# A mixture-of-experts stage: two of the eight shared-expert units moved from before the expert blocks to behind them

## The chip, the cores and the metric

One Trainium2 chip; the kernel runs on one of its cores. The metric is the device time of one launch in microseconds, the median of several runs.

## What is computed

A chain of eight residual layers over x of 4 x 512 tokens with 256 channels, each `x = x + layer(layernorm(x))`: attention and feed-forward layers in turn. The change lies in the sixth, a mixture of experts with a shared expert:

```
logits = x @ w_router.T                        # 8 experts
probs = softmax(logits); weight, idx = top_k(probs, 2); weight = weight / sum(weight)
for the two experts e of each token:
    moe_out += weight[e] * (square(relu(x @ w1[e].T)) @ w2[e].T)     # hidden width 256
shared_out = square(relu(x @ ws1.T)) @ ws2.T                         # hidden width 512
return shared_out + moe_out
```

All of it is in float32 here.

## The kernel before

The eight layers are eight stages that run one after the other, with a barrier of all engines between them. x stays in SBUF as `x_sb` (128 partitions x 16 token tiles x 256). The sixth stage is `relu_experts_stage`; it uses two helper classes, `Router` and `Slots`. Each engine has its own program, written out by hand in the order in which it is to run, and the programs meet at semaphores.

**Router.** DVE normalises the rows (`kept_rows`), PE turns them (`xT`: channels by tokens) and multiplies by the router's weights, DVE and ACT make softmax and the two best.

**Slots.** Tokens are sorted by expert into blocks of 256 rows that each belong to one expert. There are K = 23 blocks, enough for any split of the 4096 choices. DVE works out the slot of every choice (`vector_places`) and writes the rows to send into `out_rows`. POOL sends them to DRAM with 32 indirect DMAs (`pool_send`, L1892), each for 128 rows, into `xs_rows`. SP waits for all 32 and then fetches block after block (`sync_tokens`, L1835):

```
sp.wait_ge(self.scattered, 2 * self.T * 16)
for i in range(2):
    self.sync_tokens(sp, 0, i)
```

For a block PE turns its rows (`tensor_turn`, L1935), DVE copies them to `xT_block` (L2263), PE makes the first products (`up`, L2170), ACT the relu (`gate`, L2204), DVE the square (`product`, L2260), PE the second products (`down`, L2181), and ACT scales the result by the router's weight (`out`, L2213). Two buffers of everything alternate, and most of the 23 blocks run in a loop of the engines' own. POOL returns each block with two indirect DMAs to `y_rows` (`pool_return`, L1905). When all have landed, SP fetches `y_rows` with eight DMAs of 512 KB (`sync_collect`, L1879), in pairs for the four batches, and DVE adds each to `x_sb` (`vector_collect`, L2069).

**The shared expert.** It runs in eight units, of one batch (512 tokens) and one half of the hidden width each: `i, b = divmod(u, B)`. `shared_first(u)` makes the hidden rows in PSUM banks 0 and 1 (L2139; 4 products in the program, each of which the trace shows as two f32 passes, so 8 in a row), ACT makes the relu (L2198), DVE the square (L2238), `shared_second(u)` makes the output in banks 4 to 7 (L2150), and DVE adds it to `x_sb` (L2248). The first unit's first products stand before the ranks of the slots; the other units follow when the experts of the blocks are known, each unit's first products ahead of the second products of the unit before. Then PE waits until all is added, and the blocks begin:

```
for u in range(UNITS):
    if u + 1 < UNITS:
        shared_first(u + 1)
    shared_second(u)
pe.wait_ge(shared_done, UNITS * TT)
```

The semaphore counts that the change names: `relu_ready` and `y_ready` both start at 2, so K + 2 means that ACT has done the last relu, or the last scaled output, of the blocks. `shared_done` counts the adds of L2248, four per unit.

Of the kernel before, what the change touches and what calls it, by code (L numbers as in the profile page):

```python
# [24 lines left out]
TT = S // P  # L25
# [1741 lines left out]
class Slots:  # L1767
# [14 lines left out]
    K = (2 * T * P + E * (N - 1)) // N  # L1782
# [291 lines left out]
def relu_experts_stage(core):  # L2074
# [5 lines left out]
    nc, dram = core.nc, core.dram  # L2080
    FT = 2
    UNITS = 2 * B
    with Stage(core, "l2f") as st:
        router = Router(st, "l2f_router")
        slots = Slots(st, router, scaled=False)
        K, N = slots.K, slots.N
# [6 lines left out]
        shared_down, shared_done = st.sem("shared_down"), st.sem("shared_done")  # L2093
        w1_in, w2_in = [st.sem(f"w1_in{i}") for i in range(2)], [st.sem(f"w2_in{i}") for i in range(2)]
        up_full, relu_ready, hidden_ready, down_full = (
            st.sem(n) for n in ("up_full", "relu_ready", "hidden_ready", "down_full"))
# [28 lines left out]
        @block.tensor  # L2125
        def _(pe):
            ps = core.ps
            pe.sem_inc(down_full, 2)
            router.tensor(pe)
            pe.wait_ge(shared_in, 32)  # L2130

            def shared_first(u):
                i, b = divmod(u, B)
                for f in range(FT):
                    n = u * FT + f
                    if n >= 2:
                        pe.wait_ge(shared_relu, n - 1)
                    for c in range(DC):
                        last = nc.tensor.matmul(ps[:, n % 2, :], ws1[:, i, c, f * P:(f + 1) * P], router.xT[:, b, c, :],  # L2139
                                                start=(c == 0), stop=(c == DC - 1))  # L2140
                    last.then_inc(shared_up, 1)

            def shared_second(u):
                i, b = divmod(u, B)
                pe.wait_ge(shared_hidden, (u + 1) * FT)
                for j in range(TT):
                    if u:
                        pe.wait_ge(shared_done, (u - 1) * TT + j + 1)
                    for f in range(FT):
                        last = nc.tensor.matmul(ps[:, 4 + j, 0:D], hT[:, u % 2, f, j * P:(j + 1) * P], ws2[:, i, f, :],  # L2150
                                                start=(f == 0), stop=(f == FT - 1))
                    last.then_inc(shared_down, 1)

            shared_first(0)
            slots.tensor_ranks(pe)
            pe.wait_ge(slots.experts_known, 1)
            for u in range(UNITS):
                if u + 1 < UNITS:
                    shared_first(u + 1)
                shared_second(u)  # L2160
            pe.wait_ge(shared_done, UNITS * TT)

            def up(r, i):
                k = r * 2 + i
                pe.wait_ge(w1_in[i], (r + 1) * 16)
                pe.wait_ge(slots.xT_ready, k + 1)
                pe.wait_ge(relu_ready, k + 1)
                for f in range(FT):
                    for c in range(DC):
                        last = nc.tensor.matmul(ps[:, i, f * N:(f + 1) * N], w1[:, i, c, f * P:(f + 1) * P],  # L2170
                                                slots.xT[:, i, c, :], start=(c == 0), stop=(c == DC - 1))
                last.then_inc(up_full, 1)

            def down(r, i):
                k = r * 2 + i
                pe.wait_ge(w2_in[i], (r + 1) * 16)
                pe.wait_ge(hidden_ready, k + 1 + 2)
                pe.wait_ge(slots.y_ready, k + 1)
                for j in range(2):
                    for f in range(FT):  # L2180
                        last = nc.tensor.matmul(ps[:, 4 + i, j * D:(j + 1) * D], hT_b[:, i, f, j * P:(j + 1) * P],  # L2181
                                                w2[:, i, f, :], start=(f == 0), stop=(f == FT - 1))
                last.then_inc(down_full, 1)

            slots.tensor_blocks(pe, up, down)

        @block.scalar
        def _(act):
            act.sem_inc(slots.y_ready, 2)
            act.sem_inc(relu_ready, 2)  # L2190
            router.scalar(act)
            for u in range(UNITS):
                for f in range(FT):
                    n = u * FT + f
                    act.wait_ge(shared_up, n + 1)
                    if u >= 2:
                        act.wait_ge(shared_hidden, n - 3)
                    nc.scalar.activation(relu[:, u % 2, f, :], core.ps[:, n % 2, :], ACT.Relu).then_inc(shared_relu, 1)  # L2198

            def gate(r, i):  # L2200
                k = r * 2 + i
                act.wait_ge(up_full, k + 1)
                act.wait_ge(hidden_ready, k + 1)
                nc.scalar.activation(relu_b[:, i, :, :], core.ps[:, i, :].rearrange("p (f n) -> p f n", f=FT), ACT.Relu  # L2204
                                     ).then_inc(relu_ready, 1)

            def out(r, i, wait):
                act.wait_ge(down_full, r * 2 + i + 1 + 2)
                if wait:
                    act.wait_ge(slots.y_out[i], r * 32)  # L2210
                act.nop(nofuse=True)
                for j in range(2):
                    last = nc.scalar.activation(slots.y[:, i, j, :], core.ps[:, 4 + i, j * D:(j + 1) * D], ACT.Copy,  # L2213
                                                scale=slots.weight_of[:, bass.ds(r * 2 + i, 1), j])
                last.then_inc(slots.y_ready, 1)

            slots.scalar_blocks(act, gate, out)

        @block.vector
        def _(dve):  # L2220
            ps, V = core.ps, nc.vector
            dve.sem_inc(hidden_ready, 2)
            link = router.vector(dve)

            link(V.tensor_tensor(router.total[:], router.best[:, :, 0], router.best[:, :, 1], ALU.add))
            link(V.reciprocal(router.inv[:], router.total[:]))
            link(V.tensor_tensor(router.logits[:], router.chosen[:], router.probs[:, :, 0:8], ALU.mult))
            link(V.tensor_tensor(router.logits[:], router.logits[:],
                                 router.inv[:].unsqueeze(2).to_broadcast([P, B * TT, 8]), ALU.mult))
            slots.vector_places(dve, link, router.logits[:])  # L2230

            def square(u):
                for f in range(FT):
                    n = u * FT + f
                    dve.wait_ge(shared_relu, n + 1)
                    if u >= 2:
                        dve.wait_ge(shared_down, (u - 1) * TT)
                    V.tensor_tensor(hT[:, u % 2, f, :], relu[:, u % 2, f, :], relu[:, u % 2, f, :], ALU.mult  # L2238
                                    ).then_inc(shared_hidden, 1)

            def add(u):
                b = u % B
                for j in range(TT):
                    rows = core.x[:, b * TT + j, :]
                    dve.wait_ge(shared_down, u * TT + j + 1)
                    if u >= B:
                        dve.wait_ge(shared_done, (u - B) * TT + j + 1)
                    V.tensor_tensor(rows, rows, ps[:, 4 + j, 0:D], ALU.add).then_inc(shared_done, 1)  # L2248

            square(0)  # L2250
            for u in range(UNITS):
                if u + 1 < UNITS:
                    square(u + 1)
                add(u)

            def product(r, i):
                k = r * 2 + i
                dve.wait_ge(relu_ready, k + 1 + 2)
                dve.wait_ge(down_full, k + 1)
                V.tensor_tensor(hT_b[:, i, :, :], relu_b[:, i, :, :], relu_b[:, i, :, :], ALU.mult).then_inc(hidden_ready, 1)  # L2260

            def tokens(r, i):
                return V.tensor_copy(slots.xT[:, i, :, :], ps[:, 6 + i, :].rearrange("p (c n) -> p c n", c=DC))  # L2263

            slots.vector_blocks(dve, product, tokens)
            slots.vector_collect(dve)


class Places:
# [9 lines left out]
    K = (2 * T * P + E * (N - 1)) // N  # L2279
# [1135 lines left out]
```

## Time and profile before

| | us |
|---|---|
| median of 3 runs | 2109.5 (2107.59 to 2111.11) |
| the profiled execution, its own time | 2110.04 |
| its span, first to last instruction | 2108.2 |
| PE busy | 1659.6 (79%) |
| DVE busy | 1097.7 (52%) |
| ACT busy | 801.1 (38%) |
| POOL busy | 499.2 (24%) |
| sixth stage | 833.5 to 1063.2 |

The busy times are sums over all eight stages, which have different limits; for the change the rows of the sixth stage count. Since the stages are parted by barriers, what is saved in one is saved in the whole. The times below are microseconds from the start of the span.

### The profile page before, as it was taken

What the parts mean: (1) busy time and instruction counts of PE and PEld (TensorE: products, weight loads), DVE (VectorE), ACT (ScalarE), POOL (GpSimd) and SP (SyncE); (2) the same over time, 40 slices, a digit from 0 to 9 for tenths busy, and PEclk for the clock granted to TensorE, in tenths of its full rate; (3) what the DMA queues carried; (4) which work ended last, traced back from release to release, by engine and by line L of the source; (5) the groups of instructions that cost most, each with busy time, mean ns of one, the idle gap of its engine ahead of it and who ended that gap; (6) DMA issues with size and microseconds to landing.
All of it is one profiled execution on the core that took longest, in us unless ns stands there. A gap on an engine that the chain in (4) does not pass through costs nothing. (4 is left out here: it accounts for less than half of the span.)

```text
span 2108.2 us, 31233 instructions
## 1 busy us (share of the span) xinstructions
PE 1659.6 (79%) x10782; PEld 1101.9 (52%) x10782; DVE 1097.7 (52%) x2806; ACT 801.1 (38%) x1649; POOL 499.2 (24%) x534
## 2 busy tenths in 40 slices
PE   6999265756153698799649999998999984899995
PEld 2233155634121464567524674674674664688884
DVE  6442545444777533543267637637736636444443
ACT  3767001011030120113236736736736730455552
POOL 2000100000000310245430820720740532333321
PEclk9999685767585799699869999999999995899997
DMA  3000400010100701128650310320320213477775
GB/s 115 1 1 1 142 0 0 1 60 20 41 0 0 252 18 40 40 91 246 212 184 1 131 71 1 128 74 1 115 98 1 90 52 111 148 234 236 234 227 175
DMA packets 92878, 189.54 MB, mean 90 GB/s; under 512 B 10544, under 2 KB 56496, under 8 KB 92408
## 3 DMA queue, kind: packets, MB, share of 16 engines
q1 hardware_dynamic: 75384, 130.05, 19.0%
q0 software_dynamic: 17376, 57.98, 8.1%
q8 instruction: 67, 1.10, 0.2%
q14 instruction: 51, 0.42, 0.1%
HBM read 149.68 MB, written 44.40 MB: 92 GB/s over the span
## 5 line engine op out<-in xcount | busy, mean ns | idle before, releaser
L3158 ACT ACTIVATE l3x_prob<-l3x_biased,l3x_neg_max 128x512 f32<-128x512 f32 x256 | 183.6, 720 | 46.5 <-DVE l3x_neg_max L3251 46.5
L3251 DVE CUSTOM_DVE_ANT_0 l3x_biased<-ps,l3x_mask 128x512 f32<-128x512 f32 x256 | 172.8, 679 | 14.2 <-PE ps L3032 7.8
L2613 PE MATMUL ps<-l3f_x_hi,l3f_w 128*128 128x256 f16 x1012 | 172.1, 275 | 3.8 <-DVE l3f_x_lo L2740 2.4
L402 ACT ACTIVATE l0x_prob<-ps 128x1024 f32<-128x1024 f32 x128 | 122.6, 1027 | 79.7 <-PE ps L347 79.7
L3042 PE MATMUL ps<-ident,l3x_prob 128*128 128x128 f32 x1024 | 143.9, 285 | 0.0
L2613 PE MATMUL ps<-l3f_x_lo,l3f_w 128*128 128x256 f16 x506 | 139.1, 275 | 0.0
L3167 ACT ACTIVATE l3x_probT<-ps 128x512 f32<-128x512 f32 x192 | 112.4, 588 | 47.9 <-PE ps L3042 47.9
L3058 PE MATMUL ps<-l3x_probT,l3x_v 128*64 128x256 f32 x1024 | 124.6, 385 | 5.0 <-ACT l3x_probT L3167 5.0
L3042 PEld LDWEIGHTS ps<-ident,l3x_prob 128*128 128x128 f32 x1024 | 112.6, 143 | 27.1 <-issue 21.9
L2729 DVE TENSOR_TENSOR l3f_h<-l3f_silu,ps 128x256 f32<-128x256 f32 x115 | 48.4, 421 | 141.6 <-ACT l3f_silu L2678 141.6
L2613 PEld LDWEIGHTS ps<-l3f_x_hi,l3f_w 128*128 128x128 f16 x1012 | 99.8, 99 | 18.9 <-issue 4.3
L3029 PE MATMUL ps<-l3x_k_hi,l3x_q 128*128 128x512 f16 x256 | 80.0, 396 | 20.9 <-DVE l3x_neg_max L3251 20.9
L2627 PE MATMUL ps<-l3f_w,l3f_h_hi 128*128 128x256 f16 x552 | 96.2, 274 | 0.0
L3262 DVE COPY l3x_probT<-ps 128x512 f32<-128x512 f32 x64 | 44.2, 690 | 99.1 <-PE ps L3042 99.1
L3058 PEld LDWEIGHTS ps<-l3x_probT,l3x_v 128*64 128x64 f32 x1024 | 67.8, 136 | 47.3 <-issue 12.0
L2571 POOL DMA_INDIRECT y_rows<-l3f_y,l3f_y_no x46 | 45.5, 989 | 182.0 <-ACT l3f_y L2687 175.0
L2678 ACT ACTIVATE l3f_silu<-ps 128x256 f32<-128x256 f32 x138 | 52.8, 383 | 82.9 <-PE ps L2613 80.0
L2955 PE MATMUL ps<-l3x_x_hi,l3x_w 128*128 128x512 f16 x256 | 81.4, 379 | 0.0
L2798 POOL TENSOR_TENSOR l3x_raw_parts<-l3x_raw,l3x_raw_parts 128x1088 f16<-128x1088 f32 x32 | 72.2, 2256 | 2.7
L367 PE MATMUL ps<-l0x_prob,l0x_v 128*32 128x512 f32 x512 | 68.0, 604 | 3.0 <-DVE l0x_oT L456 2.5
L2627 PEld LDWEIGHTS ps<-l3f_w,l3f_h_hi 128*128 128x128 f16 x552 | 53.7, 97 | 17.8 <-issue 9.7
L2627 PE MATMUL ps<-l3f_w,l3f_h_lo 128*128 128x256 f16 x230 | 62.7, 273 | 0.0
(604 smaller groups left out, 3640.8 us busy)
## 6 DMA issues: line engine op xcount, KB each, us to landing
l3f_w<-l3f_parts SPq DMA_DIRECT2D x23, 1408.0 KB, 6.6
l3f_w<-l3f_parts SPq DMA_DIRECT2D x23, 768.0 KB, 6.4
l3x_raw<-in_l3f_weights POOLq DMA_DIRECT2D x32, 544.0 KB, 4.0
l3f_parts<-l3x_raw_parts POOLq DMA_DIRECT2D x32, 544.0 KB, 3.2
l2f_w<-in_l2f_w SPq DMA_DIRECT2D x46, 256.0 KB, 3.2
xs_rows<-in_blank_rows SPq DMA_DIRECT2D x1, 5934.0 KB, 25.4
l2f_xs<-xs_rows SPq DMA_DIRECT2D x23, 258.0 KB, 3.3
l0f_mask<-in_attention_mask SPq DMA_DIRECT2D x1, 4096.0 KB, 20.4
```

What stands on the lines that cost most here:

```text
L367: last = nc.tensor.matmul(ps[r:r + 32, AV_BANK, :], values[:, b % 2, j, 4 * g + head, :, :], probs[:, head, :], start=(j == 0 and at == 0) ...
L402: nc.scalar.activation(prob[:, n % KEPT, 2 * h:2 * h + 2, :], ps[:, bank:bank + 2, :], ACT.Sigmoid, scale=0.25).then_inc(prob_ready, 1)
L2613: last = nc.tensor.matmul(ps[:, f % RING, g * N:(g + 1) * N], w13[:, i, part, c * 2 * F + at:c * 2 * F + at + P], x[:, i, c, :], start=(n ...
L2627: last = nc.tensor.matmul(ps[:, 4 + i, j * D:(j + 1) * D], hT[0:m, i, f, j * P:(j + 1) * P], w2[0:m, i, part, f * D:(f + 1) * D], start=(n ...
L2798: G.tensor_tensor(lo, raw, hi, ALU.subtract).then_inc(self.lo_made, 1)
L2955: last = nc.tensor.matmul(out, a, b, start=(begin and n == 0), stop=(end and n == len(passes) - 1))
L3029: nc.tensor.matmul(ps[:, (u + i) % 3, :], q2[:, 2 * hp + i, tile], k_hi[:], start=True, stop=False)
L3042: last = nc.tensor.transpose(ps[:, turned_bank(unit), s * P:(s + 1) * P], prob[:, unit % 4, s * P:(s + 1) * P], core.ident[:])
L3058: last = nc.tensor.matmul(ps[rows, av_bank(group), 0:HALF].rearrange("p (j q) -> p j q", j=2), v[:, s, :], probT[:, group % 2, :, i, s * P ...
L3158: nc.scalar.activation(prob[:, unit % 4, :], biased[:, unit % 4, :], ACT.Exp, scale=-1.0, bias=neg_max[:, u // 4, u % 4:u % 4 + 1], accum_ ...
L3167: nc.scalar.activation(prob_slot(made), ps[:, turned_bank(made), :], ACT.Copy).then_inc(copied[0], 1)
L3251: V.tensor_tensor_reduce(out=biased[:, unit % 4, :], in0=ps[:, u % 3, :], in1=mask[:, u % 8 // 2, :], scale=-1.0, scalar=3.0e38, op0=ALU.a ...
```

## The change

Six of the eight units (`FRONT = 6`) stay where they were. The last two (second half of the hidden width, batches 2 and 3) stand behind the expert blocks on PE, ACT and DVE. On PE they wait for the last relu of the blocks, which frees banks 0 and 1, and then for the last scaled output, which frees banks 4 and 5. On DVE they stand ahead of the adds of the fetched rows, which wait for them. SP and POOL are unchanged; no DMA is added, removed or moved.

```diff
--- before.py
+++ after.py
@@ -2080,6 +2080,7 @@
     nc, dram = core.nc, core.dram
     FT = 2
     UNITS = 2 * B
+    FRONT = 6
     with Stage(core, "l2f") as st:
         router = Router(st, "l2f_router")
         slots = Slots(st, router, scaled=False)
@@ -2154,11 +2155,11 @@
             shared_first(0)
             slots.tensor_ranks(pe)
             pe.wait_ge(slots.experts_known, 1)
-            for u in range(UNITS):
-                if u + 1 < UNITS:
+            for u in range(FRONT):
+                if u + 1 < FRONT:
                     shared_first(u + 1)
                 shared_second(u)
-            pe.wait_ge(shared_done, UNITS * TT)
+            pe.wait_ge(shared_done, FRONT * TT)
 
             def up(r, i):
                 k = r * 2 + i
@@ -2183,19 +2184,30 @@
                 last.then_inc(down_full, 1)
 
             slots.tensor_blocks(pe, up, down)
+            pe.wait_ge(relu_ready, K + 2)
+            shared_first(FRONT)
+            pe.wait_ge(slots.y_ready, K + 2)
+            for u in range(FRONT, UNITS):
+                if u + 1 < UNITS:
+                    shared_first(u + 1)
+                shared_second(u)
 
         @block.scalar
         def _(act):
             act.sem_inc(slots.y_ready, 2)
             act.sem_inc(relu_ready, 2)
             router.scalar(act)
-            for u in range(UNITS):
+
+            def rectify(u):
                 for f in range(FT):
                     n = u * FT + f
                     act.wait_ge(shared_up, n + 1)
                     if u >= 2:
                         act.wait_ge(shared_hidden, n - 3)
                     nc.scalar.activation(relu[:, u % 2, f, :], core.ps[:, n % 2, :], ACT.Relu).then_inc(shared_relu, 1)
+
+            for u in range(FRONT):
+                rectify(u)
 
             def gate(r, i):
                 k = r * 2 + i
@@ -2215,6 +2227,8 @@
                 last.then_inc(slots.y_ready, 1)
 
             slots.scalar_blocks(act, gate, out)
+            for u in range(FRONT, UNITS):
+                rectify(u)
 
         @block.vector
         def _(dve):
@@ -2248,8 +2262,8 @@
                     V.tensor_tensor(rows, rows, ps[:, 4 + j, 0:D], ALU.add).then_inc(shared_done, 1)
 
             square(0)
-            for u in range(UNITS):
-                if u + 1 < UNITS:
+            for u in range(FRONT):
+                if u + 1 < FRONT:
                     square(u + 1)
                 add(u)
 
@@ -2263,6 +2277,12 @@
                 return V.tensor_copy(slots.xT[:, i, :, :], ps[:, 6 + i, :].rearrange("p (c n) -> p c n", c=DC))
 
             slots.vector_blocks(dve, product, tokens)
+            square(FRONT)
+            for u in range(FRONT, UNITS):
+                if u + 1 < UNITS:
+                    square(u + 1)
+                add(u)
+            dve.wait_ge(shared_done, UNITS * TT)
             slots.vector_collect(dve)
 
 
```

PE, where the blocks begin. In these rows `l2f_ws` are the shared expert's weights, `l2f_xs` the fetched rows of a block; x4 is the number of products. Before:

```order
L2150 MATMUL ps<-l2f_ws,l2f_hT_shared 128x256 x8
L2139 MATMUL ps<-l2f_xT,l2f_ws 128x512 x4
L2150 MATMUL ps<-l2f_ws,l2f_hT_shared 128x256 x8
L2139 MATMUL ps<-l2f_xT,l2f_ws 128x512 x4
L2150 MATMUL ps<-l2f_ws,l2f_hT_shared 128x256 x8
L2139 MATMUL ps<-l2f_xT,l2f_ws 128x512 x4
L2150 MATMUL ps<-l2f_ws,l2f_hT_shared 128x256 x16
L1935 MATMUL ps<-ident,l2f_xs 128x128 x4
L2170 MATMUL ps<-l2f_xT_block,l2f_w 128x256 x4
```

With the change (the lines' numbers are one higher):

```order
L2151 MATMUL ps<-l2f_ws,l2f_hT_shared 128x256 x8
L2140 MATMUL ps<-l2f_xT,l2f_ws 128x512 x4
L2151 MATMUL ps<-l2f_ws,l2f_hT_shared 128x256 x8
L2140 MATMUL ps<-l2f_xT,l2f_ws 128x512 x4
L2151 MATMUL ps<-l2f_ws,l2f_hT_shared 128x256 x16
L1935 MATMUL ps<-ident,l2f_xs 128x128 x4
L2171 MATMUL ps<-l2f_xT_block,l2f_w 128x256 x4
```

Two units, that is two groups of 4 first products and two of 8 second products, are gone from ahead of the first turn of fetched rows.

PE, from the last blocks to the end of the stage. Before:

```order
L2181 MATMUL ps<-l2f_w,l2f_hT 128x256 x4
L2170 MATMUL ps<-l2f_xT_block,l2f_w 128x256 x4
L2181 MATMUL ps<-l2f_w,l2f_hT 128x256 x8
L42 UNCONDITIONAL_BRANCH
L2947 UNCONDITIONAL_BRANCH
```

With the change:

```order
L2182 MATMUL ps<-l2f_w,l2f_hT 128x256 x4
L2171 MATMUL ps<-l2f_xT_block,l2f_w 128x256 x4
L2182 MATMUL ps<-l2f_w,l2f_hT 128x256 x8
L2140 MATMUL ps<-l2f_xT,l2f_ws 128x512 x8
L2151 MATMUL ps<-l2f_ws,l2f_hT_shared 128x256 x16
L42 UNCONDITIONAL_BRANCH
L2967 UNCONDITIONAL_BRANCH
```

The 8 first and 16 second products of the two units stand directly behind the last second products of the blocks.

DVE at the same place, with the change (L2252 is the square of a shared unit, L2262 its add, L2069 the add of fetched rows):

```order
L2045 COPY l2f_numbers_of<-l2f_xs 128x2
L2047 COPY l2f_weight_of<-l2f_xs 128x2
L2277 COPY l2f_xT_block<-ps 128x512
L2274 TENSOR_TENSOR l2f_hT<-l2f_relu 128x512
L2252 TENSOR_TENSOR l2f_hT_shared<-l2f_relu_shared 128x512 x4
L2262 TENSOR_TENSOR x_sb<-x_sb,ps 128x256 x8
L2069 TENSOR_TENSOR x_sb<-x_sb,l2f_y_in 128x1024 x8
L42 UNCONDITIONAL_BRANCH
```

The four shared squares and the eight adds of the two units stand between the last square of the blocks and the adds of the fetched rows; before, the fetched rows' adds came directly behind that square.

## Rows read from the trace of the kernel before

**Rows 1.** Stretches of stage six: length; busy PE, PEld, DVE, ACT, POOL; PEclk; DMA.

```profile
899.00:905.90 6.90, 6.90 (x25) 4.57 (x25) 2.98 (x6) 1.19 (x2) 5.38 (x6) 1.00 0.27 97
...
937.50:945.60 8.10, 5.32 (x28) 4.37 (x29) 2.31 (x8) 0.82 (x2) 0.00 (x0) 1.00 0.34 92
945.60:1033.70 88.10, 86.82 (x418) 69.94 (x417) 30.57 (x84) 29.96 (x63) 42.41 (x61) 1.00 0.80 240
...
1037.40:1050.50 13.10, 0.00 (x0) 0.00 (x0) 0.00 (x0) 0.84 (x2) 4.04 (x5) 0.61 0.43 144
1050.50:1063.20 12.70, 0.00 (x0) 0.00 (x0) 9.80 (x8) 0.00 (x0) 0.00 (x0) 0.50 0.70 223
```

**Rows 2.** Timeline, last shared units: start us, us, engine; in brackets idle before.

```profile
912.81 3.60 PE L2139 MATMUL ps<-l2f_xT,l2f_ws 128*128 128x512 f32 x8
...
919.70 3.60 PE L2139 MATMUL ps<-l2f_xT,l2f_ws 128*128 128x512 f32 x8
...
923.13 3.62 PE L2150 MATMUL ps<-l2f_ws,l2f_hT_shared 128*128 128x256 f32 x16
...
926.58 3.60 PE L2139 MATMUL ps<-l2f_xT,l2f_ws 128*128 128x512 f32 x8
...
934.76 2.32 PE L2150 MATMUL ps<-l2f_ws,l2f_hT_shared 128*128 128x256 f32 x10
...
937.60 0.66 PE L1935 MATMUL ps<-ident,l2f_xs 128*128 128x128 f32 x4 [0.51 <-DVE x_sb L2248]
```

**Rows 3.** POOL's last send, SP's fetch of rows, its us to landing.

```profile
922.70 1.07 POOL L1892 DMA_INDIRECT xs_rows<-l2f_out_rows,l2f_slot_no  x1 [0.30 <-issue]
...
925.50 0.89 SPq L1835 DMA_DIRECT2D l2f_xs<-xs_rows  x2
...
l2f_xs<-xs_rows SPq DMA_DIRECT2D x1, 258.0 KB, 2.9
```

**Rows 4.** An earlier PE wait: the burst behind it, and stretches around it.

```profile
887.18 5.13 PE L2150 MATMUL ps<-l2f_ws,l2f_hT_shared 128*128 128x256 f32 x16 [5.70 <-DVE l2f_hT_shared L2238]
...
884.00:886.00 2.00, 0.00 (x0) 0.00 (x0) 2.00 (x10) 0.00 (x0) 1.70 (x2) 1.00 0.37 132
...
888.00:889.00 1.00, 1.00 (x3) 0.78 (x3) 0.33 (x1) 0.00 (x0) 1.00 (x1) 0.50 0.00 0
...
890.00:891.00 1.00, 1.00 (x6) 0.90 (x5) 0.38 (x1) 0.00 (x0) 0.70 (x2) 0.96 0.07 25
```

**Rows 5.** Timeline, the start of the expert blocks.

```profile
939.23 1.97 PE L2170 MATMUL ps<-l2f_xT_block,l2f_w 128*128 128x256 f32 x8 [0.97 <-issue]
...
941.03 0.60 PE L1935 MATMUL ps<-ident,l2f_xs 128*128 128x128 f32 x4
...
942.61 0.69 DVE L2263 COPY l2f_xT_block<-ps 128x512 f32<-128x512 f32 x1
```

**Rows 6.** The start of the seventh stage, one stretch.

```profile
1072.80:1087.00 14.20, 7.25 (x20) 4.64 (x21) 9.84 (x21) 9.44 (x5) 7.24 (x2) 0.50 1.00 353
```

**Rows 7.** Timeline, end of the stage; then the fetches: count, KB each, us.

```profile
1033.71 3.62 PE L2181 MATMUL ps<-l2f_w,l2f_hT 128*128 128x256 f32 x16
...
1037.71 0.84 ACT L2213 ACTIVATE l2f_y<-ps,l2f_weight_of 128x256 f32<-128x256 f32 x2 [1.15 <-DMA y_rows<-l2f_y,l2f_row_no]
...
1042.13 0.96 POOL L1905 DMA_INDIRECT y_rows<-l2f_y,l2f_row_no  x1 [0.30 <-issue]
...
1050.54 2.48 DVE L2069 TENSOR_TENSOR x_sb<-x_sb,l2f_y_in 128x1024 f32<-128x1024 f32 x2 [15.31 <-DMA l2f_y_in<-y_rows]
...
1059.56 2.48 DVE L2069 TENSOR_TENSOR x_sb<-x_sb,l2f_y_in 128x1024 f32<-128x1024 f32 x2 [0.46 <-DMA l2f_y_in<-y_rows]
...
l2f_y_in<-y_rows SPq DMA_DIRECT2D x8, 512.0 KB, 7.9
```

**Rows 8.** Timeline, a POOL send beside a DVE square.

```profile
903.30 0.69 DVE L2238 TENSOR_TENSOR l2f_hT_shared<-l2f_relu_shared 128x512 f32<-128x512 f32 x1 [1.02 <-ACT l2f_relu_shared L2198]
903.41 1.41 POOL L1892 DMA_INDIRECT xs_rows<-l2f_out_rows,l2f_slot_no  x1 [0.30 <-issue]
```

## The prediction

> **What bounds the kernel now.** I read four views: busy time by stretch for the sixth stage, the timeline at the two seams that the change touches, the time of the row DMAs to landing, and the granted clock after an idle gap.
>
> The sixth stage fills 833.5 to 1063.2 us (the table above). The other stages execute the same instructions as before, so only this stage can give anything. It has three parts. While the shared expert runs, PE is busy without a gap (6.90 of 6.90 us) and POOL sends the token rows out beside it. While the expert blocks run, PE is busy 86.82 of 88.10 us. From 1037.4 on PE does nothing at all: POOL returns the last rows, they are fetched (0.70 DMA share in the last stretch), and DVE adds them up (9.80 of 12.70 us) [rows 1]. So PE work that needs none of these rows could lie in the last part for free, and in the first part it delays the blocks if their input is there. Two questions decide: how early is the blocks' input there, and does the moved work end before the fetched rows need DVE.
>
> **The front: two units leave.** The first products of three successive units start at 912.81, 919.70 and 926.58: 6.9 us a unit, and 13.77 for two. The last products end at 937.08 (934.76 + 2.32), and the first transpose of the blocks follows at 937.60, released by the last add [rows 2]. Two units fewer would put the first transpose at 923.83. But that transpose reads the first block of rows, and SP asks for it only once all 32 sends have landed: the last one is issued by POOL at 922.70, SP goes on at 925.50, and this one transfer takes 2.9 us to landing [rows 3]. 925.50 + 2.9 = 928.4. Neither POOL's sends nor SP's wait depend on the shared expert, whose first five unit periods are unchanged. So the blocks can start at 928.4, **9.2 us** earlier, and of the 13.77 us removed 4.6 turn into a PE wait for rows. PE's last product then ends at 923.3 and PE stands idle for 5.1 us.
>
> **What that idle gap costs.** There is a sister of it in this stage: PE waits 5.7 us up to 887.18, and the granted clock is 1.00 (2.4 GHz) until 886, 0.50 (1.2 GHz) from 888 to 889, and 0.96 after 890; the 16 products of that burst take 5.13 us, where the same 16 take 3.62 at full clock [rows 2, 4]. The new gap is nearly as long, so I expect the blocks to start at 1.2 GHz and to stay there about 3 us of work. At the start the blocks are a chain, not a full pipe: four transposes of 0.66 us, the DVE copies, 1.97 us of first products, relu, square, copy, next products [rows 5]. The transposes and the first products are on the chain; at half clock they take 0.66 + 1.97 = 2.6 us more. The second transposes (0.60) are hidden, since their copy waits for the square in front of it (942.61, against 941.63 for the transposes' end). I take **+2.6**. Bounds: 0 if the clock stays, as it does at 1.00 from 937.5 to 945.6 although PE is idle for 2.8 of 8.1 us; and +5.3 if the whole start runs at half clock, which doubles the 5.32 us of PE work there [rows 1], as it is 0.50 all the way from 1072.8 to 1087, where PE is busy 7.25 us in bursts, most of its instructions transposes [rows 6]. I stay between the ends because the burst at 887.18 is the nearest row.
>
> The Trainium skill speaks against the change here. "TensorE: Matmul & The Clock Gate", section "Why this matters for your kernels", says that an idle gap between matmul bursts puts the array back to its half clock; the trace agrees (0.50 behind the 5.7 us wait). Its Part 4 adds that transposes do not count as activity for that clock. By that, the four transposes would not help the clock up, and the sum would lean to +5.3 rather than +2.6; the trace is compatible with it but does not prove it.
>
> **The blocks themselves** keep their order and their 23 passes, and every DMA of SP and POOL stays where it was in its queue. Everything up to SP's fetch of the returned rows shifts by the same amount. Below I use the times of before for the tail and shift at the end.
>
> **The tail: two units arrive.** PE's last expert product ends at 1037.33 (1033.71 + 3.62). The new waits are for the last relu of the blocks, which PE's last expert products themselves needed, and, before the second unit, for ACT's last scaled output (1037.71 + 0.84 = 1038.55); that is asked for only half a unit after 1037.33, at 1040.8. So neither holds PE. ACT's first moved relu stands behind that output, and its bank is full only after half of the first products, at about 1039.05. The pair of units, from its first product to its last add, takes as long as from 919.70 to 937.6, without the half unit of second products in between that belongs to the unit before (923.13 to 926.58): 17.9 - 3.45 = 14.4 us [rows 2]. So the last add ends at 1037.33 + 14.4 = 1051.7. PE is never idle there, hence I keep full clock.
>
> DVE begins to add the fetched rows at 1050.54, 1.2 us before that. The four pairs of adds take 2.48 us each, and each starts only when its fetch has landed, the first at 1050.54, the last at 1059.56 [rows 7]. Started at 1051.7, the first three pairs run back to back until 1059.15, which is still before 1059.56. The last pair starts on time. **Cost 0**, as long as the last moved add ends before 1059.56 - 3 x 2.48 = 1052.1; the slack is 0.4 us. The cover is the fetch of 8 x 512 KB; past this point each us of delay would be paid in full.
>
> **DVE against POOL in the tail.** The moved squares now run on DVE while POOL still issues the last returns. In the front, a POOL issue that starts inside a square takes 1.41 us; an undisturbed one takes 0.96 [rows 7, 8]. In the tail, the squares of the first moved unit would lie at about 1039.9 and 1041.6, a relu behind their full banks (1039.05 and 1040.8), and POOL's last issue starts at 1042.13 [rows 7]. The returns gate SP's fetch, which is on the path. One hit is 0.45; I take **+0.3**, bounds 0 and 1.35 (three hits). "GPSIMD Engine Reference" in the Trainium skill, section 1, says that the two engines contend for SBUF in DVE instructions with two SBUF inputs, which the square is; the stretched row agrees.
>
> **The sum.** -9.2 + 2.6 + 0 + 0.3 = -6.3 us. The profiled execution took 2110.04 us (span 2108.2), so it would take 2103.7; the median of the runs is 0.5 lower, hence **2103.2 us**, 0.3% faster. About 0.2%, 4.2 us, is what a measurement can tell from no change.
>
> **The rivals.**
> The clock does not fall, or is back before the first products. For: the gap is shorter than its sister (5.1 against 5.7 us). Against: after 1037.3 the clock also fell quickly (0.61 on average up to 1050.5). Then -9.2 + 0.3 = -8.9: 2100.6 us. Chance 0.14.
>
> The clock stays at half through the whole start of the blocks: -9.2 + 5.3 + 0.3 = -3.6: 2105.9 us. For: the start is broken by DVE copies, as the bursts from 1072.8 are, which did not raise the clock [rows 6]. Against: the first products and the second transposes follow each other without a gap, as the products from 887.18 did. Chance 0.14. The Trainium skill's rule on transposes ("TensorE: Matmul & The Clock Gate", Part 4) points to this case.
>
> The tail is not covered, and the kernel is slower: the two units run at 1.2 GHz behind the blocks. Their place is between 1037.33 and the first fetched row; at half clock 13.77 us of PE work become 27.5, the last add ends at 1065.5 instead of 1051.7, the row adds at 1065.5 + 9.9 = 1075.4 instead of 1062.0: +13.4, and in sum +7.1: 2116.6 us. It decides from the point where the tail takes over 14.8 us, and outweighs the gain from 21.1 us on. For: the clock did fall at that seam. Against: it fell when PE had no work; now PE has work at once. Chance 0.07 for this, and 0.07 for a part of it (a late semaphore, code behind the loop that comes late), which leaves the time within 4.2 us of before.
>
> The change does not bring the blocks forward: the rows would have to land later than 928.4 by most of the 9.2 us. Against: SP asks for the rows at 925.50, right behind the last send [rows 3], and POOL's pace does not hang on the removed units. I fold this into the 0.07 just given.
>
> **How the numbers follow.** Forecast 0.58, full clock 0.14, half clock 0.14, slower 0.07, about the same 0.07. Faster by over 0.2%: 0.58 + 0.14 = 0.72. Within: 0.14 + 0.07 = 0.21. Slower: 0.07. The range takes in the first three cases with some 1.6 us of spread of the runs beyond the half clock case and 0.6 beyond the full clock case: 2100.0 to 2107.5; the POOL bound of 1.35 lies inside.
>
> **What the profile after would show.** Right: L1935's first transpose (the line of the first PE work of the blocks) about 9 us earlier than 937.60, behind a wait of some 5 us for the rows; a clock of 0.50 for 3 to 7 us around it; blocks as dense as before (PE busy 98 to 99% of them); the two units directly behind the last expert product at clock 1.00; the first row add straight behind the last moved add, the last one still waiting for its fetch. Wrong: a first transpose later than 930, a PE gap or half clock behind the blocks, row adds that no longer wait for their last fetch, or a fetch that is issued more than half a us later behind the last return.

## The result and the profile after

The change makes the kernel faster by 0.3%: the ratio of its time to that of the kernel before is 0.9971, with a 95% interval of 0.9962 to 0.9979. The medians are 2102.65 and 2108.62 us, of 15 runs each. One of the change's 15 runs took 4315.89 us, twice the others, and is not in the ratio; without it the median is 2102.5. The profiled execution took 2104.15 us; its span is 2102.3.

In the profiles the sixth stage starts at 833.52 us before and at 831.04 after, because the five stages ahead of it, in which nothing changed, came out 2.5 us shorter. So I compare times from the start of the stage, and its length up to the first work of the seventh stage: 229.8 us before and 223.0 after, a gain of 6.8. What lies outside the sixth stage is 1878.4 us before and 1879.3 after, and in the seven profiles of the experiments it lies between 1875.3 and 1880.9. This spread of 5.6 us is nearly as large as the gain, so single executions cannot be compared by their total times, and the stage is the better witness. Of the kernel before there is one profile only.

Busy time by stretch after, the counterparts of [rows 1] with the same columns:

```profile
896.60:903.50 6.90, 6.90 (x26) 4.57 (x25) 2.98 (x6) 1.19 (x2) 5.38 (x6) 1.00 0.27 97
921.10:924.40 3.30, 0.00 (x0) 0.00 (x0) 0.19 (x1) 0.00 (x0) 0.00 (x0) 1.00 0.49 147
924.40:935.90 11.50, 9.16 (x28) 7.02 (x29) 2.26 (x7) 0.83 (x2) 0.00 (x0) 0.55 0.34 95
935.90:1024.10 88.20, 86.97 (x419) 70.09 (x418) 30.53 (x84) 29.90 (x63) 42.32 (x61) 1.00 0.79 237
1027.90:1042.30 14.40, 13.95 (x49) 8.93 (x47) 6.04 (x12) 3.23 (x6) 4.44 (x5) 1.00 0.50 159
1042.30:1054.00 11.70, 0.00 (x0) 0.00 (x0) 9.81 (x9) 0.00 (x0) 0.00 (x0) 0.60 0.65 207
```

The front is as dense as before (6.90 of 6.90). Then comes a stretch that did not exist: from 921.1 to 924.4 PE does nothing. The start of the blocks, 8.1 us at clock 1.00 before, now takes 11.5 us at a mean clock of 0.55 (full speed is 1.00, 2.4 GHz; 0.50 is 1.2 GHz). The blocks are unchanged: 86.97 of 88.20 us. The tail, where PE had nothing to do for 13.1 us, holds 13.95 us of PE work at clock 1.00, and behind it DVE does its 9.81 us of row adds.

The timeline at the front seam, the counterpart of [rows 2, 3, 5]:

```profile
918.96 0.96 POOL L1892 DMA_INDIRECT xs_rows<-l2f_out_rows,l2f_slot_no  x1 [0.30 <-issue]
...
921.66 4.71 SPq L1835 DMA_DIRECT2D l2f_xs<-xs_rows  x3
...
924.48 0.63 PE L1935 MATMUL ps<-ident,l2f_xs 128*128 128x128 f32 x4 [3.64 <-DMA l2f_xs<-xs_rows]
...
926.07 3.75 PE L2171 MATMUL ps<-l2f_xT_block,l2f_w 128*128 128x256 f32 x8 [0.97 <-issue]
...
931.98 3.65 PE L2171 MATMUL ps<-l2f_xT_block,l2f_w 128*128 128x256 f32 x8 [1.30 <-DVE l2f_xT_block L2277]
...
937.88 1.99 PE L2171 MATMUL ps<-l2f_xT_block,l2f_w 128*128 128x256 f32 x8
```

POOL's last send ends at 919.92, SP fetches at 921.66, and the first transpose waits for these rows until 924.48. Counted from the stage's start that is 93.4 us instead of 104.1. The eight passes of first products take 3.75 us where they took 1.97, and those of the second block 3.65. The next ones, at 937.88, are back at 1.99. The four transposes at 924.48 still take 0.63 us, as long as at full clock. The granted clock (last but two in each row) tells why, as in [rows 4]:

```profile
922.00:924.00 2.00, 0.00 (x0) 0.00 (x0) 0.00 (x0) 0.00 (x0) 0.00 (x0) 1.00 0.59 165
...
926.00:928.00 2.00, 1.93 (x5) 1.60 (x6) 0.00 (x0) 0.00 (x0) 0.00 (x0) 0.50 0.40 117
932.00:934.00 2.00, 2.00 (x5) 1.64 (x6) 0.00 (x0) 0.00 (x0) 0.00 (x0) 0.50 0.44 104
...
935.00:936.00 1.00, 1.00 (x7) 0.80 (x7) 0.00 (x0) 0.33 (x1) 0.00 (x0) 0.82 0.72 238
```

The timeline at the tail seam, the counterpart of [rows 7, 8]:

```profile
1027.91 7.03 PE L2140 MATMUL ps<-l2f_xT,l2f_ws 128*128 128x512 f32 x16
1028.20 0.84 ACT L2225 ACTIVATE l2f_y<-ps,l2f_weight_of 128x256 f32<-128x256 f32 x2 [1.41 <-PE ps L2182]
...
1032.18 0.69 DVE L2252 TENSOR_TENSOR l2f_hT_shared<-l2f_relu_shared 128x512 f32<-128x512 f32 x1 [1.03 <-ACT l2f_relu_shared L2207]
...
1032.35 1.35 POOL L1905 DMA_INDIRECT y_rows<-l2f_y,l2f_row_no  x1 [0.31 <-issue]
...
1034.78 7.07 PE L2151 MATMUL ps<-l2f_ws,l2f_hT_shared 128*128 128x256 f32 x32
...
1035.18 7.92 SPq L1879 DMA_DIRECT2D l2f_y_in<-y_rows  x8
...
1041.89 0.42 DVE L2262 TENSOR_TENSOR x_sb<-x_sb,ps 128x256 f32<-128x256 f32 x1 [0.44 <-PE ps L2151]
1042.34 7.54 DVE L2069 TENSOR_TENSOR x_sb<-x_sb,l2f_y_in 128x1024 f32<-128x1024 f32 x6
1050.33 2.48 DVE L2069 TENSOR_TENSOR x_sb<-x_sb,l2f_y_in 128x1024 f32<-128x1024 f32 x2 [0.45 <-DMA l2f_y_in<-y_rows]
```

The shared products follow the last expert products without a gap (1027.91). ACT's last scaled output is ready at 1029.04, long before the second unit asks for it. The last shared add ends at 1042.31 and the row adds start at 1042.34, in one run of six; the last pair still waits 0.45 us for its fetch. So the end of the stage is set by the fetch, not by the moved work. One of POOL's four last issues took 1.35 us instead of 0.96: it started 0.17 us into a square of DVE.

Where the 6.8 us come from, in us from the stage's start, by the same rows in both profiles:

| | before | after | difference |
|---|---|---|---|
| last send ends | 90.25 | 88.88 | -1.4 |
| first transpose of the blocks | 104.08 | 93.44 | -10.6 |
| from there to the last expert product | 99.73 | 103.59 | +3.9 |
| from there to SP's fetch of the returned rows | 7.23 | 7.11 | -0.1 |
| from there to the seventh stage | 18.75 | 18.90 | +0.1 |

The -0.1 in the fourth row is a net of two terms: +0.39 for the stretched issue, and -0.53 because POOL turned to the last block's return 2.04 us behind the last expert product instead of 2.57 (its conversion of the row numbers, CAST L1900, starts at 1030.12 after and at 1039.90 before).

### The profile page after: what moved, and what is told of

Its sections match the earlier page's. It is cut to its first block and busy times, and to the rows that moved or that the text cites. A ratio compares the mean times of both kernels' runs of the same rounds, so it can differ in the third digit from the quotient of the medians.

```text
span 2102.3 us, 31232 instructions
## 1 busy us (share of the span) xinstructions
PE 1662.3 (79%) x10778; PEld 1103.9 (53%) x10782; DVE 1098.0 (52%) x2806; ACT 800.8 (38%) x1649; POOL 497.7 (24%) x534
## 5 line engine op out<-in xcount | busy, mean ns | idle before, releaser
L3271 DVE CUSTOM_DVE_ANT_0 l3x_biased<-ps,l3x_mask 128x512 f32<-128x512 f32 x256 | 173.0, 680 | 15.3 <-PE ps L3052 8.3
```

What stands on the lines that cost most here:

```text
L3271: V.tensor_tensor_reduce(out=biased[:, unit % 4, :], in0=ps[:, u % 3, :], in1=mask[:, u % 8 // 2, :], scale=-1.0, scalar=3.0e38, op0=ALU.a ...
```

## The experiments

Each kernel is the one with the change, but for the edit shown. The times are medians, beside runs of the kernel before on the same chip (2107.84 us for the first four, 2108.37 for the last three), of 5 to 11 runs each; the gap filled has 5 runs, one and a half units 6. The ratio is estimated from all the runs and need not be that of the medians: for one and a half units the medians give 0.9956. "Stage" is the length of the sixth stage in the one profile of each kernel.

| | median us | ratio to before (95%) | first transpose | blocks | last moved add | stage |
|---|---|---|---|---|---|---|
| before | | | 104.1 | 99.7 | | 229.8 |
| the change | 2102.65 | 0.9971 (0.9962 to 0.9979) | 93.4 | 103.6 | 211.3 | 223.0 |
| one unit moved | 2102.43 | 0.9974 (0.9964 to 0.9983) | 98.1 | 99.7 | 206.9 | 224.3 |
| gap filled, unused work | 2098.64 | 0.9964 (0.9951 to 0.9976) | 94.0 | 99.5 | 207.7 | 219.9 |
| one and a half units moved | 2098.47 | 0.9949 (0.9937 to 0.9961) | 94.7 | 100.2 | 206.9 | 219.9 |
| tail left out | 2102.25 | 0.9972 (0.9964 to 0.9981) | 93.3 | 102.4 | | 221.1 |
| three units moved | 2107.99 | 0.9992 (0.9977 to 1.0007) | 93.9 | 102.1 | 217.1 | 228.4 |
| tail longer by 3.44 us | 2104.37 | 0.9980 (0.9971 to 0.9990) | 93.7 | 103.2 | 214.5 | 225.8 |
| the change again | 2101.57 | 0.9970 (0.9956 to 0.9985) | 94.5 | 102.0 | 210.7 | 222.4 |

"Blocks" runs from the first transpose to the end of the last expert product; the other two columns count from the stage's start.

**One unit moved.**

```diff
-    FRONT = 6
+    FRONT = 7
```

> One unit behind the blocks instead of two. Theory (the gap in front of the blocks costs the clock): the blocks' first transpose comes 6.9 us earlier than in the kernel before, the rows are already there, PE has no gap and the granted clock stays at 1.00, so the whole 6.9 us arrive: about 2101.9 us, as good as the change or up to 1 us better, although only half as much work moved. Rival (the gap costs nothing much, only the rows' landing limits): two units gain 9 to 10 us in front and one only 6.9, so this kernel is 2 to 3 us slower than the change: about 2105.

Timeline of this kernel, PE at the front seam:

```profile
929.93 0.66 PE L1935 MATMUL ps<-ident,l2f_xs 128*128 128x128 f32 x4 [0.51 <-DVE x_sb L2262]
...
931.56 1.96 PE L2171 MATMUL ps<-l2f_xT_block,l2f_w 128*128 128x256 f32 x8 [0.97 <-issue]
...
935.68 1.99 PE L2171 MATMUL ps<-l2f_xT_block,l2f_w 128*128 128x256 f32 x8 [1.72 <-DVE l2f_xT_block L2277]
```

The rows are there when PE is: the first transpose waits only for the last add, and the first products take 1.96 us. The blocks take 99.7 us, as before. Half the move gives nearly the same median, 2102.43 against 2101.57 and 2102.65, as the theory says. The stage is 1.2 to 1.9 us longer than with two units, more than "as good or better": the first transpose comes 6.0 us earlier rather than 6.9, because the low clock behind the earlier PE wait of this stage [rows 4] lasted 6.8 us in this profile and 3.4 in that of before. Another 0.5 us lies behind the blocks, where SP's fetch comes 7.6 us after the last expert product instead of 7.1. The rival's 2105 lies above the interval, which ends at 0.9983 x 2107.84 = 2104.3.

**The gap filled with unused work.**

```diff
+            for n in range(4):
+                nc.tensor.matmul(ps[:, 2, :], ws1[:, 0, 0, 0:P], router.xT[:, 0, 0, :], start=True, stop=True)
             pe.wait_ge(shared_done, FRONT * TT)
```

> The change, with four f32 products of 128x512 (3.44 us of PE) into an unused PSUM bank right behind the sixth unit, so that the gap in front of the blocks is filled. They add work and compute nothing that is used. Theory: the granted clock stays at 1.00, the first products of the blocks take 1.97 us again instead of 3.75, and the time falls by 3.4 us against the change: about 2099.3. Rival (the slow start comes from the rows or the loop, not from the clock): no gain, or some tenths lost: 2102.7 to 2103.5.

Timeline, PE at the front seam; the first row is the added work, and the last row is a stretch of 11.5 us at the start of the blocks, with the columns of [rows 1]:

```profile
918.76 3.60 PE L2163 MATMUL ps<-l2f_xT,l2f_ws 128*128 128x512 f32 x8
...
922.19 0.60 PE L1935 MATMUL ps<-ident,l2f_xs 128*128 128x128 f32 x4
...
923.76 1.97 PE L2173 MATMUL ps<-l2f_xT_block,l2f_w 128*128 128x256 f32 x8 [0.97 <-issue]
...
927.88 1.99 PE L2173 MATMUL ps<-l2f_xT_block,l2f_w 128*128 128x256 f32 x8 [1.72 <-DVE l2f_xT_block L2279]
...
922.10:933.60 11.50, 8.73 (x44) 6.97 (x43) 3.69 (x11) 2.04 (x4) 0.19 (x1) 1.00 0.45 117
```

More work on PE, less time. The transposes start 0.5 us later than in the change, since the added products end a little behind the rows' landing; the first products take 1.97 us, the second block's 1.99. The granted clock is 1.00 over these 11.5 us, where its mean was 0.55 in the change. The blocks take 99.5 us instead of 103.6, and the stage 219.9 instead of 223.0. By total times this is less sharp: the medians fall as expected (2098.64 against 2101.57 to 2102.65), but the interval (0.9951 to 0.9976) still overlaps that of the change. The rows, the loop and the queues are those of the change, so the slow start of the change was the clock, which did not fall once the gap was filled.

**One and a half units moved.** The first products, relu and square of unit 6 go back in front.

```diff
             for u in range(FRONT):
-                if u + 1 < FRONT:
-                    shared_first(u + 1)
+                shared_first(u + 1)
                 shared_second(u)
             pe.wait_ge(shared_done, FRONT * TT)
+            pe.wait_ge(shared_relu, (FRONT + 1) * FT)
...
             pe.wait_ge(relu_ready, K + 2)
-            shared_first(FRONT)
```

ACT's and DVE's loops in front run one unit further in the same way (`rectify`, `square`), and those behind begin one unit later.

> The change, with the first products, relu and square of the seventh unit back in front of the blocks; its second products and the whole eighth unit stay behind them. It fills the gap with 3.44 us of work that is needed. Theory: clock stays at 1.00, so 3.4 us better than the change, and the tail is 3.44 us shorter, which gives nothing, since it was covered: about 2099.3. Rival (the tail was on the path): up to 3.4 us better still, 2096. Rival (clock plays no part): 2102.7 or slower.

Timeline, PE at the front seam, then DVE at the end of the stage:

```profile
924.05 3.62 PE L2151 MATMUL ps<-l2f_ws,l2f_hT_shared 128*128 128x256 f32 x16
...
928.19 0.66 PE L1935 MATMUL ps<-ident,l2f_xs 128*128 128x128 f32 x4 [0.52 <-DVE x_sb L2261]
...
929.81 1.97 PE L2171 MATMUL ps<-l2f_xT_block,l2f_w 128*128 128x256 f32 x8 [0.97 <-issue]
...
1040.02 0.42 DVE L2261 TENSOR_TENSOR x_sb<-x_sb,ps 128x256 f32<-128x256 f32 x1 [0.44 <-PE ps L2151]
1040.73 2.48 DVE L2069 TENSOR_TENSOR x_sb<-x_sb,l2f_y_in 128x1024 f32<-128x1024 f32 x2 [0.29 <-DMA l2f_y_in<-y_rows]
```

Ratio 0.9949, a median 9.4 us below the kernel before. The runs do not tell this kernel from the one with the gap filled: medians of 2098.47 and 2098.64, overlapping intervals, and 219.9 us of stage in both. Its interval (0.9937 to 0.9961) ends just below the one of the change's main comparison, which starts at 0.9962, and overlaps the wider one of the change again; with the stage's 219.9 us beside 222.4 and 223.0 I take it as better than the change. The 3.44 us of needed work fill the gap, the clock stays, and the tail has room: the row adds wait again for each fetch (0.29 us before the first pair). That the tail is 3.44 us shorter gave nothing more: from SP's fetch to the seventh stage it is 18.4 us, where it is 18.7 with the gap filled and 18.7 in the kernel below that has no tail at all, so the tail was not on the path. (That the stages are equally long is a net: the blocks start 0.7 us later here and take 0.6 longer, and SP's fetch comes 0.9 sooner behind the last expert product.)

**The tail left out.** `UNITS = 6`, and no moved unit behind the blocks: the second half of the shared expert's hidden width is missing for batches 2 and 3.

```diff
-    UNITS = 2 * B
+    UNITS = 2 * B - 2
...
-            pe.wait_ge(relu_ready, K + 2)
-            shared_first(FRONT)
-            pe.wait_ge(slots.y_ready, K + 2)
-            for u in range(FRONT, UNITS):
-                if u + 1 < UNITS:
-                    shared_first(u + 1)
-                shared_second(u)
...
-            square(FRONT)
```

> The change without its tail: the seventh and eighth unit are left out altogether (that part of the shared expert's output is missing). Theory (tail covered by the fetch of the returned rows): the same time as the change within 0.5 us, where 0.4 us come from POOL's last issue, which no square stretches now: about 2102.3. Rival (the tail is on the path in part): faster by the uncovered part, 1 us or more: below 2101.7.

Timeline, POOL's last issue and DVE's first row adds:

```profile
1033.86 0.96 POOL L1905 DMA_INDIRECT y_rows<-l2f_y,l2f_row_no  x1 [0.30 <-issue]
...
1042.27 2.48 DVE L2069 TENSOR_TENSOR x_sb<-x_sb,l2f_y_in 128x1024 f32<-128x1024 f32 x2 [15.30 <-DMA l2f_y_in<-y_rows]
```

2102.25 against 2102.65: work of 13.8 us on PE can be taken away and the median hardly moves. The interval (0.9964 to 0.9981, that is 2100.3 to 2103.8 us) is too wide to exclude the rival's 2101.7; the rows decide. DVE waits 15.3 us for the first fetch, and from SP's fetch to the seventh stage it is 18.7 us against 18.9 with the tail. POOL's last issue takes 0.96 us, and from the last expert product to SP's fetch it is 6.7 us instead of 7.1. The stage is 1.9 us shorter than the change's, of which 1.2 lie in the blocks (6.8 us of low clock, 6.3 of them there, instead of 10.2), where the tail has no part; 0.4 is POOL's, 0.2 is the fetch.

**Three units moved.**

```diff
-    FRONT = 6
+    FRONT = 5
```

> Three units behind the blocks. Theory: nothing is gained in front over the change, since the rows land at the same time (PE's gap grows by 6.9 us to about 10.5, the clock cost stays at about 3.4 us), and the tail is 6.9 us longer with 0.45 us of slack, so the first add of fetched rows starts 6.9 us later and 6.4 us of it reach the end: about 2109 us, no gain over the kernel before. Rival (the tail has more cover than I think, or overlaps with the adds): 2103 to 2105.

Timeline, PE at the front seam, then DVE's last shared add and the row adds:

```profile
928.90 1.09 PE L1935 MATMUL ps<-ident,l2f_xs 128*128 128x128 f32 x4 [10.23 <-DMA l2f_xs<-xs_rows]
...
930.95 3.47 PE L2171 MATMUL ps<-l2f_xT_block,l2f_w 128*128 128x256 f32 x8 [0.97 <-issue]
...
1051.70 0.42 DVE L2262 TENSOR_TENSOR x_sb<-x_sb,ps 128x256 f32<-128x256 f32 x1 [0.44 <-PE ps L2151]
1052.16 10.04 DVE L2069 TENSOR_TENSOR x_sb<-x_sb,l2f_y_in 128x1024 f32<-128x1024 f32 x8
```

The first transpose comes at 93.9 us, like the change's, after a PE wait of 10.2 us: the rows are the limit. The last moved add ends 5.8 us later, and the eight row adds then run as one piece of 10.04 us, with no wait for a fetch left. From SP's fetch to the seventh stage it is 25.3 us instead of 18.9, that is 6.4 more, the number expected. Nothing that the runs could tell from the kernel before is left of the gain (0.9992, with 1 inside the interval); by the stage, 228.4 against 229.8 us, it is 1.4 us.

**The tail longer by 3.44 us.**

```diff
             pe.wait_ge(slots.y_ready, K + 2)
+            for n in range(4):
+                nc.tensor.matmul(ps[:, 2, :], ws1[:, 0, 0, 0:P], router.xT[:, 0, 0, :], start=True, stop=True)
```

> The change, with four f32 products of 128x512 (3.44 us of PE) between the two moved units' work behind the blocks; they compute nothing that is used. Theory: the slack of the tail is 0.45 us, so 3.0 us of the 3.44 reach the end: about 2105.6. Rival (the tail is covered with room): no change, 2102.7.

Timeline, one of POOL's small conversions before its returns, the added work on PE, DVE's last shared add and the row adds:

```profile
1029.60 0.54 POOL L1900 CAST l2f_row_no<-l2f_numbers_of 128x2 uint32<-128x2 f32 x1
...
1030.29 3.60 PE L2191 MATMUL ps<-l2f_xT,l2f_ws 128*128 128x512 f32 x8
...
1044.27 0.42 DVE L2264 TENSOR_TENSOR x_sb<-x_sb,ps 128x256 f32<-128x256 f32 x1 [0.44 <-PE ps L2151]
1044.72 10.04 DVE L2069 TENSOR_TENSOR x_sb<-x_sb,l2f_y_in 128x1024 f32<-128x1024 f32 x8
```

The same picture on a smaller scale: the last add 3.2 us later, the row adds in one piece, the stage 2.8 us longer, the median 2.8 above that of the change again, which ran beside it (2104.37 and 2101.57). The interval (2102.3 to 2106.3 us) by itself holds the rival's 2102.7 too, so the stage decides. From the last expert product to the seventh stage it is 29.0 us instead of 26.0: 3.0 of the 3.44 arrive, as expected, and the slack of the tail was 0.4 us. None of POOL's issues is stretched here, but its last CAST takes 0.54 us instead of 0.20: it starts 0.20 us into a square, and SP's fetch comes 7.57 us behind the last product.

**The change again.**

> The change itself once more, as the yardstick for the two kernels beside it on this chip: 2102.7 us, with a second profile that shows whether the landing of the first rows (2.7 to 2.9 us behind SP's issue) and the half clock (925 to 935) repeat.

Timeline, PE at the front seam, and POOL's last two issues:

```profile
924.63 0.63 PE L1935 MATMUL ps<-ident,l2f_xs 128*128 128x128 f32 x4 [3.90 <-DMA l2f_xs<-xs_rows]
...
926.23 3.48 PE L2171 MATMUL ps<-l2f_xT_block,l2f_w 128*128 128x256 f32 x8 [0.97 <-issue]
...
931.86 1.99 PE L2171 MATMUL ps<-l2f_xT_block,l2f_w 128*128 128x256 f32 x8 [1.72 <-DVE l2f_xT_block L2277]
...
1029.31 1.19 POOL L1905 DMA_INDIRECT y_rows<-l2f_y,l2f_row_no  x1 [0.76 <-POOL l2f_row_no L1900]
...
1030.80 1.40 POOL L1905 DMA_INDIRECT y_rows<-l2f_y,l2f_row_no  x1 [0.30 <-issue]
```

The picture repeats, the length of the low clock does not: only the first block's first products are slow (3.48), the second block's are at 1.99, and the blocks take 102.0 us instead of 103.6. Here two of POOL's issues are stretched, to 1.19 and 1.40.

## Why the prediction was right, and where it was off

The forecast was 2103.2 us in a range of 2100.0 to 2107.5, -6.3 us; measured were 2102.65, a ratio that makes -6.1 of 2108.6, and -6.8 in the stage. By the steps:

**The front, -9.2.** The mechanism held: the blocks start 2.7 to 3.0 us behind SP's fetch in all five profiles in which PE waits for the rows, the 13.77 us were cut short by the rows, and PE waits for them. The term was mis-sized by 1.4 us in the profile, -10.6. The unit periods held: PE's last shared product ends 89.8 us from the stage's start, as the prediction had it. What did not hold is the silent assumption beside it, that the sends end when they did: they ended 1.4 us earlier. 1.2 of that is one send, the sixth, which took 2.71 us in the profile of before and 1.50 or 1.51 in all eight profiles since. The first row is of before, the second of after:

```profile
886.45 2.71 POOL L1892 DMA_INDIRECT xs_rows<-l2f_out_rows,l2f_slot_no  x1 [0.30 <-issue]
...
883.99 1.50 POOL L1892 DMA_INDIRECT xs_rows<-l2f_out_rows,l2f_slot_no  x1 [0.30 <-issue]
```

Why it took longer there is open; with one profile of the kernel before, it is not known whether it does so often. It cost nothing before, since the sends had 9 us of cover, and it counts now that the blocks wait for them. The idle gap was therefore 3.6 us, not 5.1. Over the four other profiles that wait for rows the front is 9.6 to 10.8 us shorter than before.

**The clock, +2.6.** Right in kind, small in size, and made up of other parts than forecast: the blocks are 3.9 us longer in the profile after, and 2.4, 2.7, 3.5 and 2.2 in the four other profiles with a gap; the mean of the five is 2.9. The bounds of 0 and 5.3 hold all of them. The prediction had the first transposes and the first block's first products slow. In the profile after, the clock fell only behind the transposes (they took 0.63 us), and the first products of two blocks were slow: 3.75 - 1.97 = 1.8 us and 3.65 - 1.99 = 1.7 us. The term depends on when the clock falls and comes back, which differs from run to run (3.4 to 10.2 us of low clock), so it has no single value; that 2.6 came out near the mean of 2.9 is in part luck. Without a gap (one unit, gap filled, one and a half units) the blocks take 99.5 to 100.2 us. That the clock is the cause is shown by the filled gap, which adds work, holds the clock at 1.00 and saves 4 us in the blocks. The rival "the clock does not fall" is excluded for the five profiled executions with a gap; the rival "half clock through the whole start" came close twice: low for 10.2 us in the profile after and in that of the longer tail, though the cost was 3.9 and 3.5 and not 5.3. The Trainium skill's remark that transposes do not count as activity ("TensorE: Matmul & The Clock Gate", Part 4) stays open: no run here had transposes alone behind a gap. The 5.3 us to which the prediction took it was reached in none of the five.

**The tail, 0.** Right: the last pair of row adds still waited for its fetch, by 0.45 us against a slack of 0.4 that was forecast. Leaving the tail out gave nothing, and lengthening it by 3.44 us cost 2.8. The rival that made the kernel slower, a tail at half clock, did not happen in any profile: the clock was 1.00 wherever shared products stood behind the blocks.

**DVE against POOL, +0.3.** Right: one issue at 1.35 us, +0.39, and 0.4 us less from the last product to the fetch without the squares. It is not the same each time: two issues were stretched in the change again, none in the longer tail, with one unit moved, with one and a half or with the gap filled. In three of these it was POOL's last CAST that started inside a square and took 0.54 to 0.63 us instead of 0.20, which the prediction did not count among the hits; with one and a half units there was no hit.

**The sum** is near to a few tenths by luck: two errors balance, 1.4 us more in front and 1.3 us more for the clock. The rest, the same other stages, holds within their spread of 5.6 us between profiles. Of the signs that the prediction named, two came out otherwise in the profile after: the wait for the rows was 3.6 us and not some 5, and the clock was low for 10.2 us and not for 3 to 7.

## What to carry to other kernels

Moving work out of the way of a critical path pays only up to the moment at which the next input lands; what is moved beyond that becomes a gap, and a gap on PE costs a second time, through the clock, behind it. So move just as much as leaves PE busy until the input is there, in half units if need be: here one unit gave 5.4 us by the medians, one and a half gave 9.4, two gave 6, and three nothing that the runs could tell. And for work that is put under a transfer, compute how late it may end without moving the last consumer, not the first: here the first row add stood 7.2 us behind SP's fetch instead of 6.0, 1.2 us late, at no cost.

## What the runs showed of the hardware that was not expected

A PE wait of 3.6 us in the change, and one of 2.6 in the kernel without a tail (90.7 to 93.3 from the stage's start), was followed by a granted clock of 0.50; the wait that I had read in the profile of before was of 5.7 us, so I had given the shorter gap a chance to escape. The same profile holds shorter waits that I had not read. Two of 3.20 us stand in the fourth stage, each between two groups of the same products; the first left the clock where it was, behind the second it fell (timeline rows, then stretches with the columns of [rows 1]):

```profile
608.75 0.61 PE L1146 MATMUL ps<-l1f_xqT,l1f_gateT 128*128 128x512 bf16 x2 [3.20 <-DVE l1f_hT L1243]
...
619.92 0.61 PE L1146 MATMUL ps<-l1f_xqT,l1f_gateT 128*128 128x512 bf16 x2 [3.20 <-DVE l1f_hT L1243]
...
610.00:612.00 2.00, 2.00 (x16) 0.90 (x13) 1.25 (x3) 1.53 (x3) 0.00 (x0) 1.00 0.00 0
...
621.00:622.00 1.00, 1.00 (x3) 0.30 (x2) 0.18 (x1) 0.60 (x1) 0.00 (x0) 0.50 0.00 0
```

So the length of a wait did not by itself decide whether the clock fell, and the chance of 0.14 for a clock that stays could have been taken from more rows than one.

A wait of 10.2 us cost no more than one of 3.6 (2.4 us against 3.5 and 3.9). In the five profiles with a gap the price follows how long the clock stayed low once the blocks had begun: 10.2 us in two (3.9 and 3.5 us), 6.3, 5.1 and 3.4 in the others (2.7, 2.4 and 2.2). With three units moved the clock had fallen 5.1 us before the rows came, so half of its 10.2 us of low clock lay in the wait. And the same kernel, profiled twice, had 10.2 and 3.4 us of low clock behind it.
